# GpSimd's closing gathers, in pairs behind events of TensorE's late tiles

**Profile.** How to read it: one execution, slowest core, us unless ns; L and a number is a source line. 1 busy time by engine, 2 the same in 40 slices (tenths; PEclk the granted TensorE clock), 3 DMA queues, 4 the chain that set the end, 5 groups by cost and what they waited for, 6 DMA issues and landing times.

```text
span 1062.9 us, 26419 instructions
## 1 busy us (share of the span) xinstructions
PE 954.7 (90%) x9244; PEld 729.4 (69%) x9245; DVE 604.4 (57%) x1179; ACT 634.3 (60%) x1023; POOL 393.2 (37%) x483
## 2 busy tenths in 40 slices
PE   3589998888888887989999999999999999999983
PEld 1344554445454545878888899899989889887872
DVE  6875999797978765672444333333333333336765
ACT  4498997878787786543554544545454544535453
POOL 4564567676657455372022000000000000058883
PEclk9799999999998899999999999999999999999997
DMA  5443444544435367487864111111111111155552
GB/s 195 156 147 115 150 150 143 171 136 148 150 115 180 114 209 243 147 310 260 294 219 142 39 59 39 52 47 44 55 39 59 39 52 38 55 160 154 178 154 74
DMA packets 71625, 138.98 MB, mean 131 GB/s; under 512 B 8192, under 2 KB 37120, under 8 KB 71424
## 3 DMA queue, kind: packets, MB, share of 16 engines
q1 hardware_dynamic: 48896, 93.96, 26.5%
q10 hardware_dynamic: 16512, 27.27, 8.2%
q0 software_dynamic: 6144, 16.79, 4.7%
HBM read 79.79 MB, written 58.20 MB: 130 GB/s over the span
## 4 chain that ended last, share of the span: by engine, by line
PE 55%; POOL 18%; DVE 12%; issue 8%; ACT 6%; DMA 1%; ACTq 0%; DVEq 0%; POOLq 0%
PE hb L1516 20%; PE yb L1532 19%; POOL wts L608 6%; PE pv_bank L1310 3%; PE hb L1372 3%; POOL xg_rows L566 2%; PE yb L1409 2%; ACT prob L666 2%; PE ma L1319 2%; POOL nat L533 2%; PE tr L1392 2%; PE slot L1288 1%; POOL nat L540 1%; POOL nat L541 1%; PE slot L1297 1%
## 5 line engine op out<-in xcount | busy, mean ns | idle before, releaser
L823 ACT ACTIVATE hf<-hb,b 128x256 f32<-128x256 f32 x392 | 159.9, 468 | 233.2 <-PE hb L1516 216.5
L1180 DVE TENSOR_TENSOR hh<-hf,hh 128x1024 f16<-128x1024 f32 x98 | 122.1, 1246 | 209.7 <-ACT hh L828 209.7
L1516 PE MATMUL hb<-xgT,wts 128*128 128x256 f16 x1872 | 210.8, 273 | 0.6 <-ACT hf L823 0.4
L1532 PE MATMUL yb<-wts,hh 128*128 x1872 | 210.7, 273 | 0.0
L608 POOL DMA_INDIRECT wts<-y_rows,keep_rows x64 | 68.2, 1066 | 383.3 <-DMA y_rows<-yb 363.7
L1532 PEld LDWEIGHTS yb<-wts,hh 128*128 128x128 f16 x1872 | 183.1, 98 | 21.3
L1516 PEld LDWEIGHTS hb<-xgT,wts 128*128 x1872 | 181.5, 98 | 21.3 <-issue 0.9
L666 ACT ACTIVATE prob<-slot 128x1024 f32<-128x1024 f32 x160 | 162.5, 1044 | 31.9 <-PE slot L1297 31.7
L828 ACT ACTIVATE hh<-hf 128x1024 f16<-128x1024 f32 x98 | 103.6, 1057 | 3.1
L1319 PE MATMUL ma<-wqkv,xTh 128*128 128x512 f16 (+1 forms) x384 | 83.3, 366 | 15.6 <-DVE xTh L890 9.9
L1288 PE MATMUL slot<-stk 64*128 64x128 f16 (+3 forms) x512 | 65.0, 313 | 34.8 <-DVE stk L1122 12.7
(11 more groups left out here) (171 smaller groups left out, 1393.2 us busy)
## 6 DMA issues: line engine op xcount, KB each, us to landing
stage<-in_w_all SPq DMA_DIRECT2D x36, 512.0 KB, 5.0
w_split<-chunk_hl SPq DMA_DIRECT2D x36, 512.0 KB, 2.9
wts<-w_split SPq DMA_DIRECT2D x8, 2048.0 KB, 9.8
y_rows<-yb ACTq DMA_DIRECT2D x39, 256.0 KB, 2.0
xg<-xg_rows ACTq DMA_DIRECT2D x37, 256.0 KB, 2.7
xTf<-in_xT SPq DMA_DIRECT2D x8, 512.0 KB, 3.8
xin<-in_x SPq DMA_DIRECT2D x8, 512.0 KB, 5.8
resid<-y SPq DMA_DIRECT2D x16, 256.0 KB, 4.2
```

The lines of the kernel that those rows point to most:

```text
L823: act.activation(hf[:, c, :], hb[c // 2][:, (c % 2) * TT:(c % 2) * TT + TT], ACT.Relu, bias=bias, scale=1.0 / WS).then_inc(S("relu_done"), 1)
L1180: dve.tensor_tensor(hh[:, par, 1, cs, :], hf[:, cs, :], hh[:, par, 0, cs, :], ALU.subtract).then_inc(S("h_lo"), 1)
L1516: last = pe.matmul(hb[hc // 2][:, (hc % 2) * TT:(hc % 2) * TT + TT], weights(e, c, w, hc * P, P), xgT[:, par, x * DC + c, :], start=(n == ...
L1532: last = pe.matmul(ybank[par][:, j * D:(j + 1) * D], hh[:, par, x, hc, P * j:P * j + P], weights(e, DC + hc * D // CH, w, hc * D % CH, D), ...
```

**Timings so far.**

| what | us |
|---|---|
| median of three runs | 1063.91 (1062.2 to 1064.23) |
| the profiled execution, its time | 1064.63 |
| the profiled execution, its span | 1062.9 |
| last store of `y_rows` landed, first gather starts | 938.14 |
| TensorE busy from 932 to 1063, of 131 us | 105.0 |
| GpSimd idle between 938.14 and 1043, longest single gap | 0.6 |
| ScalarE's `finish` waits for GpSimd's shift, 14 times, in all | 50.6 |
| TensorE waits for ScalarE's ReLU (3 times) and VectorE's low part (2 times), in all | 7.1 and 7.8 |
| 64 gathers on GpSimd, mean | 1.066 each |

**Reference program.**

```
x = _layernorm(x + attention(x))
shared = relu(normed @ sw1 + sb1) @ sw2 + sb2
scores, idx = jax.lax.top_k(probs, 2)
routed = einsum('teo,te->to', eo, comb)     # two rows per token, weighted
x = _layernorm(x + shared + routed)
```

**Modification.** The gathers of a job are issued in two pairs (k = 0 and 1). Pair p = 2n + k, from p = 5 on, first waits for event e = p - 5. Events come three to a late tile m, from m = 46: half of its hidden products (`h_done`), its low parts complete (`h_lo`), and `y_done` at m, the output of the tile before it.

```diff
+AHEAD = 5
...
-                def gather_routed(n):
+                def gather_routed(n, k):
 
                     s, slot = JOBS[n][0], n % DEEP
-                    if n >= DEEP:
+                    if n >= DEEP and k == 0:
                         wait_apart(pool, S, "routed_added", n - DEEP + 1)
-                    for k in range(TOPK):
-                        for j in range(2):
-                            col = s * 2 * TOPK + j * TOPK + k
-                            pool.indirect_dma_start(yk[slot][:, k, j, :], None, a["y_rows"],
...
+                    e = 2 * n + k - AHEAD
+                    if e >= 0:
+                        m = N_EARLY + N_ROUTED + 1 + e // 3
+                        if e % 3 == 0:
+                            wait_apart(pool, S, "h_done", m * (HC // 2) + 2)
+                        elif e % 3 == 1:
+                            wait_apart(pool, S, "h_lo", m * 2 + 2)
+                        else:
+                            wait_apart(pool, S, "y_done", m)
+                    for j in range(2):
+                        col = s * 2 * TOPK + j * TOPK + k
+                        pool.indirect_dma_start(yk[slot][:, k, j, :], None, a["y_rows"],
...
                 for n in range(4):
-                    gather_routed(n)
+                    for k in range(TOPK):
+                        gather_routed(n, k)
                 for n in range(N_SHARED):
                     root(n)
                     if n + 4 < N_SHARED:
-                        gather_routed(n + 4)
+                        for k in range(TOPK):
+                            gather_routed(n + 4, k)
```

More of the change, by code:

```diff
@@ L598, in _ @@
                 steps(step)
-                def gather_routed(n):
+                def gather_routed(n, k):
                     s, slot = JOBS[n][0], n % DEEP
-                    if n >= DEEP:
+                    if n >= DEEP and k == 0:
                         wait_apart(pool, S, "routed_added", n - DEEP + 1)
-                    for k in range(TOPK):
-                        for j in range(2):
-                            col = s * 2 * TOPK + j * TOPK + k
-                            pool.indirect_dma_start(yk[slot][:, k, j, :], None, a["y_rows"],
-                                                    bass.IndirectOffsetOnAxis(ap=keep["rows"][:, col:col + 1], axis=0)
-                                                    ).then_inc(S(f"y_gathered{slot}"), 16)
+                    e = 2 * n + k - AHEAD
[10 more added lines that the diff above has]
+                        pool.indirect_dma_start(yk[slot][:, k, j, :], None, a["y_rows"],
+                                                bass.IndirectOffsetOnAxis(ap=keep["rows"][:, col:col + 1], axis=0)
+                                                ).then_inc(S(f"y_gathered{slot}"), 16)
                 def root(n):
```

**Predicted.** GpSimd was taken to set the pace in the closing stage, with two new waits binding: 1063.9 + 4.5 (pair 27) + 0.5 (pair 30) + 0.5 (roots and stores bunching) = 1069.4 us, range 1066.4 to 1073.

**After the run.** Run time went up by 0.53%.

| | before | after |
|---|---|---|
| median, ten runs of each | 1062.85 us (1060.54 to 1064.6) | 1068.73 us (1065.99 to 1070.41) |
| ratio | | 1.0053, 95% interval 1.0038 to 1.0068 |
| span of the profiled execution | 1062.9 us | 1064.6 us |
| its first gather starts | 938.14 us | 933.79 us |
| first gather to the end of the span | 124.8 us | 130.8 us |

The kernel is 0.55% slower by the medians and 0.53% by the estimate from all runs. The two profiled spans differ by only 1.7 us. The one of after came to its closing stage 4.35 us earlier. In the six traced executions of this study the first gather starts anywhere between 933.8 and 938.1 us, and none of the new waits lies ahead of it in the program. So stretches are compared: from the first gather to the end, and, sharper, from GpSimd's root 8, which lies just ahead of every wait that binds.

What follows compares the result with a forecast made beforehand.

Steps and rivals of the forecast that it cites:

- base of 1063.9 us: Whole kernel: the time the forecast's sum started from, before adding 4.5, 0.5 and 0.5 us.
- GpSimd sets the pace, so a wait on it is on the path.: Closing stage: GpSimd runs with gaps of 0.2 to 0.6 us until 1043, so time a wait adds there counts.
- Waits whose event is past are free, and nothing is spread out.: GpSimd's gathers: already-satisfied waits cost about nothing, done beside a running gather; GpSimd has no idle time to spread.
- The wait of pair 27 costs 4.5 us.: Second pair of job 13: waits for h_lo at 1030.66 us, started at 1026.33; about 4.5 us lost, everything behind shifts.
- At pair 24 gather and event nearly coincide, at no cost.: First pair of job 12: event and gather nearly coincide; not counted among the two binding waits, no time added.
- The wait of pair 30 is largely hidden, 0.5 us for landing and 0.5 for roots and stores that bunch.: First pair of job 15: h_lo 6.9 us after its old start, largely hidden; 0.5 us added, plus 0.5 for end bunching.

**Why the prediction was right, and where its terms were off.**

The main cause of the slowdown is one of the 27 new waits. Pairs of gathers are numbered p = 2n + k, so pair 27 is the second pair of job 13, and pairs 24 and 30 are the first pairs of jobs 12 and 15. In the closing stage GpSimd issues gathers and computes roots with gaps of at most 0.6 us. Now it waits before pair 27 for the low parts of the last tile but one. These low parts exist only some 8.5 us after a root that GpSimd itself has computed just before (root 9 at 1019.12, low parts complete at 1027.59 in the trace of after), because ScalarE finishes that root's job ahead of the tile's ReLUs. With that wait alone the kernel took 1065.97 us, 1.0038 times the time before (1061.84 us, run beside it), and the stretch from root 8 to the end grew by 4.0 us, where the whole change adds 5.7. With the three waits that bind alone, those of pairs 24, 27 and 30, it took 1067.0 us and the stretch grew by 5.4. With every event taken three places earlier, and 24 waits still in, it took 1061.44 us, 0.9996 times the time before.

The forecast was 1069.4 us in a range of 1066.4 to 1073; measured was 1068.73. Its base of 1063.9 us became 1062.85 when ten runs were taken, so the fair comparison is of the differences: +5.5 us forecast, +5.9 between the medians, +5.7 by the stretch.

- *GpSimd sets the pace, so a wait on it is on the path.* Held for pair 27, and the chain of waits of after runs through that wait. It is a rule with an end, though, as the forecast said: the wait of pair 30 was the longest, 8.29 us when it was the only one, and cost 0.6 us.
- *Waits whose event is past are free, and nothing is spread out.* Held: with 24 such waits the stretch from root 8 to the end took 47.77 us, 47.85 before. By the Trainium skill, "Advanced Engine Details and Errata", section "Network/Comms", reading a semaphore value from the sequencer takes 50 to 100 ns; laid end to end that would be 1.2 to 2.4 us for 24, an estimate from that page. The run shows none of it on the path. The reason that the forecast gave, that they run beside a gather, is only argued; no run here separates it.
- *The wait of pair 27 costs 4.5 us.* The mechanism held, the size was 4.0 us. The forecast took the 4.33 us from the pair's old start to its event, and some 0.2 for the wake-up. The wake-up was 0.8 (low parts complete at 1027.59, gather at 1028.39). Against that, with this wait alone, GpSimd won back 0.3 us in the gather ahead of root 10 and 0.8 between roots 10 and 11, which the forecast did not have.
- *At pair 24 gather and event nearly coincide, at no cost.* This is the step that missed. The event lay 0.2 us ahead of the gather before (1016.77 and 1016.98), but a gather that has to wait follows its event by 0.8 us, so the wait bound. The pair came later, and the next gather too (gap 0.81 us in place of 0.49). It cost 0.9 us from root 8 to root 9 (8.06 us in place of 7.15), and nothing stood in the sum for it.
- *The wait of pair 30 is largely hidden, 0.5 us for landing and 0.5 for roots and stores that bunch.* The first is what was measured: after the change the additions of job 15 follow the low parts by 7.41 us, 6.91 before, and VectorE waits 0.37 us for the last gather. Its parts were off: 0.8 us from the event to the first gather, 4.8 for the four gathers and 1.8 from there to landing, where the forecast had none, 5.2 and 2. The second is nothing: from the additions of job 15 to the end it takes 11.36 us after (1053.24 to 1064.6) and 11.42 before (1051.48 to 1062.9), although roots 12 to 14 now come in one row.

So the missed 0.9 us of pair 24 was offset by 0.5 for bunching that did not come and 0.5 too much for pair 27. The mechanism and the main term were right; that the sum came out within 0.2 us of the stretch is luck in part.

TensorE had no share in the loss. Its last output step waited 11.55 us for the low parts in place of 7.50:

```profile
1044.63 7.26 PE L1532 MATMUL yb<-wts_s,hh 128*128 128x256 f16 x48 [7.50 <-DVE hh L1180]
```

```profile
1045.88 7.09 PE L1543 MATMUL yb<-wts_s,hh 128*128 128x256 f16 x48 [11.55 <-DVE hh L1191]
```

The step took 7.26 us before and 7.09 after, against 5.40 for a step with no wait ahead of it. In both the granted clock was 0.50 in the step's first 3 us and 1.00 in its last 2, so it began at 1.2 and ended at 2.4 GHz. By the Trainium skill, "TensorE: Matmul & The Clock Gate", section "What's actually happening", the array is at the lower clock after a time of idleness; the rows agree, and a longer idle time made the step no slower. The hidden step of tile 53 took 7.08 us after and 5.42 before; it took 7.04 with the events three places earlier too, where the stretch was that of before.

**What to carry to other kernels.**

Before an engine is made to wait for an event of another, follow the event back: if it hangs on something that the waiting engine itself has just produced, the wait adds a full trip through the other engines to that turn of the engine that sets the pace. Lay the old start of every gated instruction beside the time of its event: waits with a clear lead of the event are free (a lead of 3.0 us, at pairs 15 and 21 of the changed kernel, left the gap ahead of the gather at 0.30 us), one on which the two coincide already cost 0.9 us here, and one whose event is behind is worth its length only as far as the next engine has no other work. An engine that runs without a gap has nothing to be spaced. Whether spacing helps one that has time to spare was not tried here.

**What the runs showed of the hardware that was not expected.**

- An indirect gather on GpSimd that waits starts 0.8 us after its event: 0.82 at pair 24, 0.81 at pair 27 and 0.82 at pair 30 of the changed kernel, from the end of VectorE's low parts to the gather's start. The same engine's root, a small tensor operation, follows VectorE's variance by 0.08 us (1057.38 to 1057.46), and TensorE's matmul follows the low parts by 0.05 us (1045.83 to 1045.88). The chain of waits has this time as "issue", 0.76 us. The gather's wait is an instruction of its own with a semaphore increment behind it; how the 0.8 us divide between these and the gather is not shown.
- With the wait of pair 27 alone, GpSimd's turn of four gathers and a root after the standstill took 6.35 us in place of 7.13 (6.63 in the changed kernel). Most of that is one short operation: the one on the shift took 0.29 us in place of 0.96, while the gap behind it grew from 0.16 to 0.46. The other part is two gathers, 0.95 us each where they took 1.19 and 1.12; why they differ is left open.
- The operation on the shift is long whenever VectorE writes low parts. In the six traces it started beside them 36 times, took 0.94 to 0.96 us each time, and ended 0.04 to 0.07 us after them; the other 60 times it took 0.19 to 0.34 us. Before and after, at root 10, with the low parts beside the first one (they end at 1030.66 us):

```profile
1029.77 0.96 POOL L618 TENSOR_TENSOR shift_f<-rstd_f,mean_neg_f 128x2 f32<-128x2 f32 x1
```

```profile
1031.54 0.29 POOL L627 TENSOR_TENSOR shift_f<-rstd_f,mean_neg_f 128x2 f32<-128x2 f32 x1
```

The standstill moved GpSimd's roots off VectorE's low parts. That the one holds up the other is inferred from these times; no run moved them alone.
